# Vision block, attention stage: spread of value heads moved to GpSimd, copies of turned values moved forward on ScalarE, filler products on TensorE

## The chip, the core and the metric

The kernel runs on one core of a Trainium2 chip. The metric is the device time of one execution in microseconds. A core has TensorE (matrix products, PE in the profile), VectorE (DVE), ScalarE (ACT), GpSimd (POOL) and SyncE (SP), each with an instruction stream of its own; they meet at semaphores only. TensorE writes to PSUM (eight banks), the other data lie in SBUF.

## What is computed

A transformer block on 64 small images of 64 x 64 x 3: patch embedding to 16 tokens and a class token each (64 x 17 tokens of 192 values), layer norm, quantised attention with 12 heads of 16 values, then a mixture of 8 experts with one expert for each token. Cut to the part that the change touches:

```python
y = x @ fq_weight(w_qkv).T + b_qkv
y, _ = fq_act(y)                       # one scale over all of y
q, k, v = ...                          # 64 images, 12 heads, 17 tokens, 16 values
attn = jnp.einsum('bhnd,bhmd->bhnm', q, k) * attn_scale
attn, s_attn = fq_act(attn)            # one scale over all scores
attn = int_log_softmax(attn, s_attn)   # powers of two
o = jnp.einsum('bhnm,bhmd->bhnd', attn, v)
o, _ = fq_act(o)                       # one scale over all of o
```

`fq_act` rounds to 8 bits with a scale made of the minimum and the maximum over the whole tensor. So the work stops three times for a maximum over all partitions, which GpSimd makes.

## The kernel before

The engines' programs are written out by hand, each in its own block of the kernel, and the order in them is the order of execution. Twelve heads go as two groups of six (`g` 0 and 1; `HG = 6`); scores are made for seven images at once (`GI = 7`, ten groups `G`), values are turned for ten images at once (`VB = 10`, seven steps a head group, 14 in all; steps 6 and 13 have four images).

**Scores.** TensorE multiplies masked queries with keys that are spread into blocks, one block for each head (L582, 64 products for each head group, of 102 columns). Before them it turns the tokens for the router (L558) and multiplies them (L568). The first part of group 0 waits for `k_exp_ready` 1, the second (from `GH = 4`) for 2, group 1 for 3 and for `k_exp_ready_a`. VectorE takes row maxima and minima of each of five banks of scores (L1001, L1002), reduces them (L925) and asks GpSimd for the maximum over the partitions (L397). From that VectorE makes scales and the constants of the integer softmax in some twenty tiny instructions (L932 to L1029), while ScalarE makes one rounded bound (`bound`, L1390) and scales the scores out of PSUM (L1444 to L1449, which announce `attn_scaled`). VectorE's L1044 waits for two of those and for its own constants.

**Values.** `v_ready` tells that the rounded keys and values `kv_t` are there (L992). "Spreading" one head is one instruction over all 1088 tokens with a 0/1 mask as scale: it writes `v_exp_t` (`spread`, L298 on VectorE, L1419 on ScalarE). VectorE spreads heads 0 to 2 of group 0 and later head 3, in its wait for GpSimd; ScalarE spreads heads 4 and 5 and all six of group 1. TensorE then turns `v_exp_t` (L598) into three banks of PSUM in rotation (5, 6, 7); step n waits until the copy of step n - 3 is done. ScalarE copies each step to `v_exp` (`v_out(n)`, L1432). Copies 0 and 1 lie behind the scaling of the scores, 2 to 4 inside the softmax, 5 to 13 after its last Exp.

**Softmax.** It runs over 120 groups of 17 in two halves: VectorE subtracts the maxima (L1044, L1046), ScalarE makes quotients and powers (L1455, L1459), VectorE the polynomial (L1050 to L1058), ScalarE Ln and Exp (L1469, L1472, each with a table load; Exp announces `y0_ready`), VectorE rounds to powers of two in three parts (L1079 to L1087, `p_ready`).

**Products with values.** TensorE turns probabilities (`turn_probs`, L608) and multiplies (`attend`, L615, of 17 columns). ScalarE and, for the last part, VectorE copy the turned probabilities (L290). VectorE takes the maxima of the results (L885, L886), and L925 and L397 make the third maximum.

GpSimd's queue in this stretch holds nothing but the three maxima, each behind a wait for `stat_ready`.

The function `warm(n)` issues n products of 128 x 128 on ones whose result nobody reads; it is called with 36 at the start and with 28 before the tokens are sorted.

## Time and profile before

| | |
|---|---|
| median of 3 runs | 263.22 us (263.05 to 263.8) |
| the profiled execution | 262.76 us, span of its instructions 261.0 us |
| TensorE (PE) busy | 195.2 us, 75% of the span |
| VectorE (DVE) busy | 168.3 us, 64% |
| ScalarE (ACT) busy | 115.0 us, 44% |
| GpSimd (POOL) busy | 43.3 us, 17% |
| chain that ended last | PE 51%, DVE 19%, ACT 15%, DMA 5%, issue 5%, POOL 3% |

Times in the profile count from the start of the span. An engine's busy time counts overlapping instructions once, so the duration of one TensorE product is longer than the distance from one to the next; the time of a row that merges several, divided by their number, gives that distance. The chain is followed back from the last instruction to what released each step.

### The profile page before, as it was taken

The numbers are of one execution on the slowest core, as the hardware profiler recorded it, in microseconds if no ns is written. First come the engines' busy times: TensorE is split into PE (matmuls) and PEld (weight loads), VectorE is DVE, ScalarE is ACT, GpSimd is POOL, SyncE is SP. The second block draws the span as 40 slices with busy tenths as digits, with TensorE's granted clock in tenths as the row PEclk, the third lists the DMA queues.
The fourth block names the chain that finished last, engine by engine and source line by source line (L and its number), as shares of the span: only waits on it lengthen the run. The fifth ranks groups of instructions, "written<-read, shape, count | busy, mean of one in ns | idle before, by whom it ended". The sixth has DMA issues, their size and how long they took to land.

```text
span 261.0 us, 4399 instructions
## 1 busy us (share of the span) xinstructions
PE 195.2 (75%) x1523; PEld 176.3 (68%) x1524; DVE 168.3 (64%) x439; ACT 115.0 (44%) x158; POOL 43.3 (17%) x64
## 2 busy tenths in 40 slices
PE   3899776969969944237963232988799999999990
PEld 3799753645668944236961132987799999999990
DVE  0286856796879989999967998942344444344221
ACT  1459082774588799997106420005221322222210
POOL 8301021000000000000000003581113213113112
PEclk9999975986965555555555555799999999999997
DMA  6979999920000000000007400024300000000000
GB/s 251 328 203 217 209 222 301 328 87 0 3 0 1 3 0 0 0 3 0 3 0 233 135 0 3 32 77 121 122 3 18 21 15 6 1 15 15 30 5 0
DMA packets 15519, 19.64 MB, mean 75 GB/s; under 512 B 1319, under 2 KB 13288, under 8 KB 15248
## 3 DMA queue, kind: packets, MB, share of 16 engines
q1 hardware_dynamic: 12944, 17.00, 23.8%
q0 software_dynamic: 1184, 1.69, 2.0%
q10 hardware_dynamic: 1376, 0.75, 1.1%
q8 instruction: 9, 0.15, 0.2%
q14 instruction: 6, 0.05, 0.1%
HBM read 16.14 MB, written 4.03 MB: 77 GB/s over the span
## 4 chain that ended last, share of the span: by engine, by line
PE 51%; DVE 19%; ACT 15%; DMA 5%; issue 5%; POOL 3%; DVEq 0%; POOLq 0%; ACTq 0%
PE ps L707 14%; PE ps L718 11%; PE ps L534 7%; PE ps L481 5%; PE ps L615 4%; ACT area_d L1432 4%; DMA area_a<-in_x_dram 3%; POOL slots L412 2%; PE ps L582 2%; ACT area_c L1352 2%; PE ps L469 2%; DVE area_c L298 2%; ACT area_c L1356 2%; DVE small L885 2%; DVE area_a L957 2%
## 5 line engine op out<-in xcount | busy, mean ns | idle before, releaser
L707 PE MATMUL ps<-area_a 96*128 96x128 f32 (+1 forms) x384 | 45.7, 274 | 1.2 <-issue 0.7
L707 PEld LDWEIGHTS ps<-area_a 96*128 96x128 f32 (+1 forms) x384 | 44.2, 191 | 1.7 <-issue 1.0
L718 PE MATMUL ps<-w_sb,area_a 128*128 x192 | 33.7, 326 | 0.0
L718 PEld LDWEIGHTS ps<-w_sb,area_a 128*128 128x128 f32 x192 | 30.9, 190 | 0.0
L534 PE MATMUL ps<-area_c,w_t 96*96 96x512 bf16 (+1 forms) x108 | 23.6, 388 | 6.7 <-DVE area_c L879 6.7
L1520 ACT ACTIVATE area_a<-ps 128x768 f32<-128x768 f32 x16 | 13.0, 810 | 35.3 <-PE ps L707 35.3
L422 POOL DMA_INDIRECT out_dram<-area_a x16 | 17.7, 1104 | 62.2 <-DVE area_a L1246 62.2
L1241 DVE TENSOR_TENSOR area_a<-ps,area_c 128x192 f32<-128x192 f32 x16 | 5.7, 357 | 29.5 <-PE ps L718 29.5
L598 PE MATMUL ps<-identb,area_a 96*102 96x96 bf16 x128 | 12.4, 288 | 15.9 <-ACT area_d L1432 13.7
L534 PEld LDWEIGHTS ps<-area_c,w_t 96*96 96x96 bf16 x108 | 12.6, 146 | 17.1 <-DVE area_c L879 7.5
L598 PEld LDWEIGHTS ps<-identb,area_a 96*102 96x102 bf16 x128 | 11.5, 204 | 16.8 <-ACT area_d L1432 14.0
L481 PE MATMUL ps<-area_d,area_a 128*128 128x192 f32 x96 | 18.3, 344 | 1.2 <-ACT area_a L1312 1.2
L481 PEld LDWEIGHTS ps<-area_d,area_a 128*128 128x128 f32 x96 | 16.6, 202 | 1.5 <-DVE area_a L768 1.4
L1364 ACT ACTIVATE area_a<-ps,small 96x512 f32<-96x512 f32 (+1 forms) x18 | 10.9, 645 | 12.7 <-PE ps L534 12.7
L1234 DVE COPY area_a<-w_sb 97x768 f32 x16 | 9.2, 577 | 11.1 <-issue 8.9
L397 POOL PARTITION_ALL_REDUCE small<-small x3 | 1.3, 417 | 91.1 <-DVE small L925 91.1
L1513 ACT COPY area_a<-ps 96x256 f32<-96x256 f32 x16 | 5.9, 368 | 23.2 <-PE ps L694 23.2
L582 PE MATMUL ps<-area_c,area_a 96*119 96x102 bf16 x128 | 13.5, 304 | 2.2 <-DVE area_c L298 2.0
L582 PEld LDWEIGHTS ps<-area_c,area_a 96*119 96x119 bf16 x128 | 13.0, 219 | 2.6 <-DVE area_c L298 2.6
L885 DVE TENSOR_REDUCE small<-area_a 96x1 f32<-96x512 f32 (+2 forms) x18 | 11.6, 644 | 3.9 <-ACT area_a L1364 3.4
L886 DVE TENSOR_REDUCE small<-area_a 96x1 f32<-96x512 f32 (+2 forms) x18 | 11.6, 642 | 0.0
L1432 ACT COPY area_d<-ps 102x960 bf16<-102x960 bf16 (+1 forms) x14 | 11.5, 886 | 0.0
(233 smaller groups left out, 359.6 us busy)
## 6 DMA issues: line engine op xcount, KB each, us to landing
w_sb<-in_L_ffn_W_dram SPq DMA_DIRECT2D x2, 2304.0 KB
w_sb<-in_L_ffn_W_dram SPq DMA_DIRECT2D x6, 768.0 KB, 11.7
area_a<-in_x_dram SPq DMA_DIRECT2D x2, 1536.0 KB, 10.2
slots<-area_c SPq DMA_DIRECT2D x1, 1568.0 KB, 8.1
area_a<-slots SPq DMA_DIRECT2D x1, 1176.0 KB, 8.3
area_c<-in_L_ffn_b_dram SPq DMA_DIRECT2D x1, 768.0 KB, 8.9
area_d<-in_L_tok_W_dram ACTq DMA_DIRECT2D x1, 576.0 KB, 10.4
area_d<-in_L_attn_w_qkv_dram SPq DMA_DIRECT2D x1, 432.0 KB, 9.6
```

The lines of the kernel that those rows point to most:

```text
L422: pool.indirect_dma_start(out=out_rows, out_offset=bass.IndirectOffsetOnAxis(ap=slot_row[:, t:t + 1], axis=0), in_=y_out[k], in_offset=Non ...
L481: mm = pe.matmul(ps[:, 4 + j % 2, 0:C], x_t[j % 2][:, k, :], tokw_sb[:, k, :], start=k == 0, stop=k == KC - 1)
L534: mm = pe.matmul(ps[0:HALF, bank, col:col + b - a], w_t[:, k, c * HALF:(c + 1) * HALF], x_part[0:HALF, q, k, a:b], start=n == 0, stop=n == 5)
L582: mm = pe.matmul(ps[0:R, G // 2, (G % 2) * 2 * M + g * M:(G % 2) * 2 * M + (g + 1) * M], qmask[0:HALF, g, b, :], k_exp[0:HALF, g, b, :, :] ...
L598: mm = pe.transpose(bank_b(5 + n % 3)[0:M, (b - b0) * HALF:(b - b0 + 1) * HALF], v_exp_t[0:HALF, g, b, :, :], identb[0:HALF, 0:HALF])
L707: mm = pe.matmul(ps[:, 2 * k + f // 3, (f % 3) * 128:(f % 3 + 1) * 128], w1_tile[k][0:p, c, f * 128:(f + 1) * 128], xg_t[k][0:p, c, :], st ...
L718: mm = pe.matmul(ps[:, 4 + k, 0:C], h_t[k][:, f, :], w2_sb[:, bass.ds(e, 1), f, :], start=f == 0, stop=f == FC - 1)
L885: mark(v.tensor_reduce(stat[p, 0, 1 + i:1 + i + n], values, AX.X, ALU.max))
L886: mark(v.tensor_reduce(stat[p, 1, 1 + i:1 + i + n], values, AX.X, ALU.min, negate=True))
L1364: act.activation(y_sb[h96, c, a:b], ps[h96, bank, col:col + b - a], ACT.Identity, bias=bq_col[h96, c:c + 1], scale=w_scale[h96, c:c + 1]). ...
L1432: act.copy(v_exp[0:M, g, b0:b0 + m, :], bank_b(5 + n % 3)[0:M, 0:m * HALF].rearrange("p (b c) -> p b c", c=HALF)).then_inc(v_exp_ready, 1)
L1520: act.activation(h_t[k].rearrange("p (a f) t -> p a (f t)", a=2), ps[:, 2 * k:2 * k + 2, 0:FH], ACT.Gelu).then_inc(h_ready, 1)
```

## The change

Values of head group 1 are spread by GpSimd, one instruction a head, three before the second maximum and three behind it, with a semaphore of its own, `v_exp_t_ready_p`. ScalarE spreads heads 3 to 5 of group 0, VectorE 0 to 2. `kv_t` moves to the end of its area. ScalarE copies steps 0 to 4 of the turned values before the bound of the scores, 5 and 6 behind the two powers, 7 and 8 ahead of the second Ln, and 9 to 13 after the last Exp. Fillers: 20 behind the products of L568, 6 ahead of the second part of group 0, 24 ahead of group 1, 60 once `y0_ready` is 2, and 12 between the turning of probabilities and the first products with values.

```diff
-        kv_t = part(area_d, 0, [4, T], BF16)
+        kv_t = part(area_d, RD - 2 * T, [4, T], BF16)
...
-        K_HEADS, V_HEADS = 4, (3, 4)
+        K_HEADS, V_HEADS = 4, 3
...
-            for i in range(3):
+            def maximum_of(i):
                 pool.wait_ge(stat_ready, i + 1)
                 pool.partition_all_reduce(gout, gin, 128, RMAX).then_inc(all_max, 1)
+
+            def value_blocks(heads):
+                for h in heads:
+                    pool.tensor_scalar(v_exp_t[0:HALF, 1, :, h, :], kv_t[0:HALF, 3, :].rearrange("p (b n) -> p b n", n=N),
+                                       head_mask[0:HALF, h:h + 1], None, ALU.mult).then_inc(v_exp_t_ready_p, 1)
+
+            maximum_of(0)
+            pool.wait_ge(v_ready, 1)
+            value_blocks(range(HG // 2))
+            maximum_of(1)
+            value_blocks(range(HG // 2, HG))
+            maximum_of(2)
...
-            def warm(n):
+            def warm(n, bank=WARM_BANK):
 
                 for _ in range(n):
-                    pe.matmul(ps[:, WARM_BANK, 0:128], ones_b[:, :], ones_b[:, :], start=True, stop=True)
+                    pe.matmul(ps[:, bank, 0:128], ones_b[:, :], ones_b[:, :], start=True, stop=True)
...
             mm.then_inc(lg0_psum, 1)
-
+            warm(20, 0)
 
             for g in range(2):
                 for G in range(NG):
 
+                    if (g, G) in ((0, GH), (1, 0)):
+                        warm(6 if g == 0 else 24)
...
             pe.wait_ge(lg0_ready, 1)
-            pe.wait_ge(v_exp_t_ready, 2)
+            pe.wait_ge(v_exp_t_ready, 1)
             for g in range(2):
-                pe.wait_ge(v_exp_t_ready_a, g + 1)
+                if g == 0:
+                    pe.wait_ge(v_exp_t_ready_a, 1)
+                else:
+                    pe.wait_ge(v_exp_t_ready_p, HG)
...
+            pe.wait_ge(y0_ready, 2)
+            warm(60, 0)
             pe.wait_ge(v_exp_ready, NV)
             pe.wait_ge(p_ready, 1)
             turn_probs(0)
             turn_probs(1)
+            warm(12, 0)
             pe.wait_ge(pt_ready_a, 2)
...
-            spread(v.tensor_scalar, v_exp_t, kv_t, 2, 0, 0, B, range(V_HEADS[0]), v_exp_t_ready, mark)
+            spread(v.tensor_scalar, v_exp_t, kv_t, 2, 0, 0, B, range(V_HEADS), v_exp_t_ready, mark)
...
-            over_all(5, 2, lambda: spread(v.tensor_scalar, v_exp_t, kv_t, 2, 0, 0, B, range(*V_HEADS), v_exp_t_ready, mark))
+            over_all(5, 2)
...
-            spread(scaled, v_exp_t, kv_t, 2, 0, 0, B, range(V_HEADS[1], HG), v_exp_t_ready_a, mark)
-            spread(scaled, v_exp_t, kv_t, 3, 1, 0, B, range(HG), v_exp_t_ready_a, mark)
+            spread(scaled, v_exp_t, kv_t, 2, 0, 0, B, range(V_HEADS, HG), v_exp_t_ready_a, mark)
...
+            for n in range(5):
+                v_out(n)
             bound(q_a, 2)
...
-            v_out(0)
-            v_out(1)
             for i in range(2):
...
                                bias=exp_c[0:R], scale=-8388608.0).then_inc(power_ready, 1)
-                if i == 0:
-                    v_out(2)
+                v_out(5 + i)
 
             for i in range(2):
                 if i == 1:
-                    v_out(3)
-                    v_out(4)
+                    v_out(7)
+                    act.wait_ge(v_exp_t_ready_p, HG)
+                    v_out(8)
                 act.wait_ge(e_ready, i + 1)
...
-            for n in range(5, 14):
+            for n in range(9, 14):
                 v_out(n)
```

## Rows read from the trace of the kernel before

**Rows 1.** The page, TensorE's granted clock in 40 slices of 6.5 us, tenths:
```profile
PEclk9999975986965555555555555799999999999997
```

**Rows 2.** Chain of work in order of time: start us, us, what:
```profile
85.09 5.86 PE ps L582 x56
...
92.53 0.49 DVE small L1002
...
93.51 0.53 POOL small L397
...
98.19 1.29 DVE area_c L1044
...
114.27 6.85 ACT area_d L1432 x9
...
121.94 1.22 ACT area_a L290 x2
...
136.76 0.18 DVE small L925
```

**Rows 3.** Busy time by stretch: PE, PEld, DVE, ACT, POOL, clock, DMA:
```profile
88.00:90.00 2.00, 2.00 (x23) 2.00 (x22) 2.00 (x5) 2.00 (x3) 0.00 (x0) 0.50 0.00 0
...
166.00:168.00 2.00, 2.00 (x14) 2.00 (x13) 2.00 (x10) 0.00 (x0) 1.69 (x2) 0.99 0.15 50
```

**Rows 4.** Timeline of TensorE: start us, us, engine, line, operation, shapes, count:
```profile
70.97 0.96 PE L568 MATMUL ps<-ws_sb,area_c 96*128 96x8 f32 x8
...
75.06 0.99 PE L568 MATMUL ps<-ws_sb,area_c 96*128 96x8 f32 x4 [0.58 <-ACT area_c L1395]
...
77.46 3.04 PE L582 MATMUL ps<-area_c,area_a 96*119 96x102 bf16 x28 [1.40 <-DVE area_c L298]
...
81.11 10.62 PE L582 MATMUL ps<-area_c,area_a 96*119 96x102 bf16 x100 [0.61 <-DVE area_c L298]
...
162.22 3.15 PE L438 MATMUL ps<-ones_b 128*128 128x128 bf16 x28
```

**Rows 5.** Timeline around the second maximum, ScalarE and VectorE:
```profile
86.32 9.13 ACT L1419 ACTIVATE area_a<-area_d,small 96x1088 bf16<-96x1088 bf16 x8 [2.17 <-DVE area_d L992]
86.32 1.39 DVE L298 TENSOR_SCALAR area_a<-area_d,small 96x1088 bf16<-96x1088 bf16 x3
...
90.97 0.58 DVE L1001 TENSOR_REDUCE row_max<-ps 119x24 f32<-119x408 f32 x1 [0.33 <-PE ps L582]
...
95.35 0.37 ACT L1390 ACTIVATE small<-small 128x1 f32<-128x1 f32 x1
...
96.91 0.68 ACT L1447 ACTIVATE area_c<-ps,small 119x408 f32<-119x408 f32 x1
```

**Rows 6.** Timeline ahead of the second Ln:
```profile
108.14 1.80 ACT L1432 COPY area_d<-ps 102x960 bf16<-102x960 bf16 x2
108.59 1.28 DVE L1058 SCALAR_TENSOR_TENSOR area_c<-area_a,small,area_c 119x1020 f32<-119x1020 f32 x1
```

**Rows 7.** Timeline of the probabilities and the products with values:
```profile
119.33 1.22 DVE L1087 SCALAR_TENSOR_TENSOR area_a<-area_a 119x1020 bf16<-119x1020 f32 x1
...
121.16 1.24 PE L608 MATMUL ps<-identb,area_a 119*102 119x119 bf16 x10 [1.08 <-ACT area_d L1432]
...
126.39 5.26 PE L615 MATMUL ps<-area_a,area_d 102*96 102x17 bf16 x64
...
128.28 0.58 DVE L1087 SCALAR_TENSOR_TENSOR area_a<-area_a 119x408 bf16<-119x408 f32 x1
...
132.16 0.41 DVE L290 COPY area_a<-ps 102x476 bf16<-102x476 bf16 x1 [1.81 <-PE ps L608]
```

**Rows 8.** GpSimd: one group by line, then the timeline at 157 to 159 us:
```profile
L377 POOL MEMSET area_a<- 128x1392 f32 (+1 forms) x5 | 6.7, 1369 | 15.1 <-PE ps L481 12.6 <-PE ps L469 2.5
...
157.14 2.22 POOL L406 TENSOR_TENSOR pay<-rstd,pow_e 128x6 f32<-128x6 f32 x2 [8.25 <-DVE rstd L1159]
...
158.85 0.29 DVE L1172 SCALAR_TENSOR_TENSOR area_a<-area_a,small,lg 128x72 f32<-128x72 f32 x1
```

More of the change, by code:

```diff
@@ L231, in vit_tower @@
         qmask_zero, k_ready, k_exp_ready, k_exp_ready_a = (sem(n) for n in ("qmask_zero", "k_ready", "k_exp_ready", "k_exp_ready_a"))
-        v_ready, s_psum, v_exp_t_ready, v_exp_t_ready_a, v_psum, v_exp_ready = (sem(n) for n in (
-            "v_ready", "s_psum", "v_exp_t_ready", "v_exp_t_ready_a", "v_psum", "v_exp_ready"))
+        v_ready, s_psum, v_exp_t_ready, v_exp_t_ready_a, v_exp_t_ready_p, v_psum, v_exp_ready = (sem(n) for n in (
+            "v_ready", "s_psum", "v_exp_t_ready", "v_exp_t_ready_a", "v_exp_t_ready_p", "v_psum", "v_exp_ready"))
         attn_scaled, xi_ready, q_ready, e_ready, y0_ready, power_ready, p_ready, pt_psum, pt_ready_v, pt_ready_a, av_psum = (sem(n) for n in (
```

## The prediction

> **What bounds the kernel now.** I began with the page. Its clock line [rows 1] shows TensorE mostly at 2.4 GHz to about 72 us and again from about 166 us, and at 1.2 GHz all the time between, which is where this change works. Everything before 76 us and after the end of the attention is left alone, so I read only that stretch, first with the chain of work in order of time [rows 2]. It goes: scores on TensorE (L582) to about 91.7; the last maxima on VectorE; the all-reduce on GpSimd at 93.51; a string of tiny VectorE instructions until L1044 at 98.19; the softmax, handed to and fro between VectorE and ScalarE, to 114.27; nine copies of turned values on ScalarE (L1432) to 121.12; turning of probabilities, products with values; the last maxima on VectorE, and the maximum of them (L925) at 136.76. I call 98.19, 114.27 and 136.76 the three marks, and sum the change by them. After the third nothing of the change is left.
>
> **Part 1: fillers ahead of the scores.** The last product of L568 starts its group at 75.06 and is over at 76.05; the scores of head group 0 begin at 77.46, and go at 0.104 us each, 5.86 us for 56 [rows 2, 4]. The change puts 20 fillers before them, 6 before group 0's second part, 24 before group 1. A filler costs 0.107 us at 1.2 GHz (28 in 3.15 less a tail of 0.15) [rows 4], and I take half at 2.4 GHz, as the products of L568 do: 8 in 0.96 at 70.97, at the high clock, 4 in 0.99 at 75.06, at the low one [rows 4]. 20 of them cover 76.05 to 78.2, 0.75 us past the start of today's scores. Group 0's 28 products then end at 81.1; that costs nothing, since today TensorE is through at 80.5 and starts its next 36 only at about 81.1, when the keys are there.
> What follows hangs on the clock. What rows show: it rose at 166.0, 3.8 us after 28 fillers had begun [rows 3, 4]; it did not rise in 6.6 us of back-to-back scores, as in the stretch from 88 to 90, wholly busy at 0.50 [rows 3]. Here 20 fillers are followed by 28 scores, 6 fillers, 36 scores, 24 fillers: more filler than has raised it in the trace, but with scores between.
> (a) If it is up by about 82: 6 fillers and 36 scores at 0.052 end at 83.4, 24 fillers take 1.35 and end at 84.8, and group 1 starts as today at 85.09, when k_exp is ready. Its 64 products end at 88.5 instead of 91.73. VectorE then is the bound: its three heads of values end at 87.7, its ten reductions of 0.49 (1.0 for a pair) [rows 2] follow without a gap, and the wait of 0.33 for TensorE at 90.97 is gone [rows 5]. Mark 1: -0.3, and -0.4 with the short waits around it.
> (b) If it rises only within the 24 fillers: group 0 ends at 85.4, the fillers at 87.7, group 1 at 91.1. VectorE can begin its first pair at 88.55, 0.9 later than today, less the 0.33 that it no longer waits. Mark 1: +0.5.
> (c) If it doesn't rise: the fillers end at 87.9, the scores at 94.6, 2.8 late, and Part 2 adds 1.5.
> I take (a): the three groups of fillers are 5.4 us of them within 12 us.
>
> **Part 2: ScalarE's order.** ScalarE does 8 heads of values in 9.13 us, 1.14 each, from 86.32 [rows 5]. It now does 3, to 89.75, and 5 copies of turned values (0.86 each, from 6.85 us for seven long and two short ones [rows 2]) ahead of its bound (L1390), which starts at 95.35 today [rows 5]. From the bound to the end of L1447, which L1044 waits for, is 2.24 us [rows 5]; L1044 starts at 98.19, so the bound may start as late as 95.9 for nothing. In case (a) TensorE turns values from 88.5, the copies run from 89.8 to 94.3: hidden, by 1.6 us. In (b) they end at 96.3, against a limit of 96.4: just hidden. In (c) TensorE starts to turn at 94.6, each step of turn and copy goes at 0.94, and the last copy ends at 100.3; the limit there is 98.7: +1.6. Queued behind these waits for v_psum on ScalarE are the bound and all scaling of the scores, and VectorE waits for that.
> Between marks 1 and 2 ScalarE has three long copies today (number 2 between the two halves, 3 and 4 ahead of the second Ln); it gets three long ones and one short one (numbers 5, 7, 8 and 6). The short one, 4 images of 10, lies ahead of the Ln table load, where ScalarE is the chain: +0.45. Copies 3 and 4 end at 109.94, VectorE's L1058, which Ln waits for, at 109.87 [rows 6], so no slack there absorbs it. Mark 2 in case (a): -0.4 + 0.45 = 0, that is 114.3.
> Early waits for values: copy 7 needs GpSimd's six heads turned; it is called for at about 108.
>
> **Part 3: GpSimd's six heads.** No row shows such an instruction there. The low end is its memset, five of them with 4 x 1392 + 2048 elements in 6.7 us [rows 8], which gives 0.96 us for 1088; the high end adds the fixed cost of its other arithmetic, 1.1 us (2.22 for two, of 6 and 3 columns) [rows 8]: 2.1 us. I take 1.3, near the memset, since one operand streams. GpSimd starts at 86.35; the all-reduce that is queued behind the first three is called for at 93.4, so they may cost 2.35 each before VectorE waits: free at both ends. The other three run from 94.0 to 98, or to 100.3 at the high end, and are wanted at about 108: free. kv_t moves to the far end of area_d, so that copies don't overwrite it; that costs nothing, as nothing else lives there then. VectorE loses its fourth head (0.5 us), which lies in its wait for the all-reduce: 0.
> The Trainium skill (GPSIMD Engine Reference, section 3.1) gives 1.8 cycles for an element in a well-unrolled loop, an estimate of 1.6 us a head, and by that too nothing waits. No row here shows it.
>
> **Part 4: the tail of copies and the fillers ahead of the probabilities.** After mark 2, nine copies (6.85 us) hold the start of L608, at 121.16, though the first probabilities are there at 120.55 (end of L1087) [rows 2, 7]. Five stay: 4 x 0.86 + 0.45 = 3.9 us, so values are ready at mark 2 + 3.9. TensorE, having turned the last values after the second of these copies, starts 60 fillers at mark 2 + 2.2. All at 1.2 GHz they take 6.4 us; if the clock rises after 3.8 us, as at 162 us, 36 take 3.8 and 24 take 1.35, together 5.2. I take 5.5: turning starts at mark 2 + 7.7, that is 0.8 later than today (114.27 to 121.16 is 6.9). Turning 10 (half a microsecond), the two copies (1.2 [rows 2]) and 12 fillers inside that wait bring the first products with values to +9.4. At 1.2 GHz the 96 products before the last part cost 0.082 each (5.26 / 64 [rows 7]), at 2.4 GHz 0.042. The products have 17 columns, and the clock may fall under them: it fell in the slice from 71.8 under small products [rows 1]. I take two thirds at the high rate: 2.7 + 2.6 + 0.5 for turning 6 = 5.8, hence +15.3. The last probabilities come at +14.6 (end of L1087 at 128.86 [rows 7]).
> Today VectorE's copy of the last turned probabilities waits 1.81 us for TensorE, runs from 132.16 to 132.57, and L925 follows at 136.76 [rows 7, 2]: 4.2 for six reductions, 0.3 of it waiting. Then: the turning at +15.3, the copy at +15.9 to +16.3 (VectorE has done the first two reductions by then), then 4.2 as today, and 0.4 more of waiting for the last products: +20.9. Today mark 3 lies at +22.5. Part 4: -1.5. Bounds: if TensorE is through before +14.6, VectorE alone is left, eight reductions of 0.65 and the copy, 14.6 + 5.2 + 0.4 = 20.2, or -2.3; if the clock never rises there, turning starts at +8.7, products at +11, everything is 2.1 later than today: +2.1.
>
> **Sum.** Mark 1 -0.4, mark 2 +0.45, mark 3 -1.5: -1.45 us on the profiled execution's 262.76 us (span 261.0, 1.8 around it), 261.3. That execution is 0.46 below the median of 263.22, so I give 261.8 for the median. The forecast case's own range is 260.6 to 262.9: Part 4's best end of 0.8 more below; above, the clock rising 2 us later and a third less of the late gain.
>
> **Rivals.**
> R1, the clock rises only within the 24 fillers, case (b). For it: scores of 102 columns stand between the fillers, and they alone raised nothing. Sum +0.5 + 0.45 - 1.5 = -0.55: 262.7.
> R2, it does not rise before the scores are through, case (c): +2.8 + 1.6 + 0.45 - 1.5 = +3.4: 266.6. Against it speak 24 fillers in a row, near the 28 that did it at 162; for it, that they are shorter than the 3.8 us which that took. It decides once the second group's scores start later than 86.
> R3, slower, GpSimd holds VectorE. The two heads' spreads start at the same time on both engines (86.32), and GpSimd's second three start with the tiny VectorE instructions that follow the all-reduce (93.51, 0.53 [rows 2]), all on the chain. If each VectorE instruction there has to let a GpSimd one finish, two or three of 1.1 to 1.3 us are waited for: +2.5 in the middle of 0 to 3.9, hence 264.3. It hurts from the point where GpSimd's three run at all beside VectorE's string. Against it: L1172 at 158.85, with two SBUF operands, took 0.29 while GpSimd was in L406 (157.14 to 159.36) [rows 8]. That is few elements.
> The Trainium skill (SBUF — State Buffer, Who interferes with whom) says that VectorE's second port pair is GpSimd's only one and is locked for a whole instruction, the other side waiting. By that rule R3 holds; the row does not show it.
> R4, the late fillers do not do what they are for: the clock rises late and falls before the products, which gives Part 4 some +1.5 in place of -1.5: 264.8.
>
> **Chances.** Forecast 0.46, R1 0.16, R2 0.14, R3 0.15, R4 0.09. To hold 8 in 10 the range takes in all but R2 and the far end of R3: 260.5 to 265.3. A difference of 0.3%, 0.8 us, is about what a measurement of this kernel can tell from none. Faster by more: most of the forecast case and a third of R1, 0.44. Within: the rest of both and the low end of R3, 0.22. Slower: R2, R4 and most of R3, 0.34.
>
> **What would show it.** The clock at 1.00 from 82 to 89 and scores ending near 88.5 prove (a); L1001 starting after 88.5 proves (b) or (c). Copies 0 to 4 must end before the bound is called for. VectorE's three spreads in 1.4 us, and some 4.2 us from the all-reduce's end to L1044, disprove R3. L608 should start 7 to 8 us after the second Exp, and the maxima end 21 us after it. I am wrong most cheaply on the clock: every filler costs 0.1 us of TensorE if it stays low.

## The result: 272.29 us, slower, and the profile after

The changed kernel takes 272.29 us (median of 4 runs, 272.21 to 273.71) beside 263.13 for the kernel before on the same chip: a ratio of 1.0386, interval 1.0295 to 1.0476. Forecast were 261.8 us and at most 265.3. The profiled execution took 272.21 us (span 270.5), 9.45 more than the 262.76 of before. Medians here are over all runs of a kernel, while ratios and their intervals leave out its slow runs, those over 1.5% above its fastest (in the last kernel below these are 3 of 12, and with them its ratio would be 0.994 instead of 0.991). The source lines of the kernel after have moved: L397 is still the all-reduce, L401 is GpSimd's new instruction; L925 is now L945, L1044 to L1058 are L1064 to L1078, L582 is L596, L598 is L615, L608 is L625, L615 is L632, L1432 is L1451.

The three marks of the prediction divide the difference. A fourth point, `v_ready`, closes off what lies before the change's first effect on VectorE.

| us | before | after | difference |
|---|---|---|---|
| `v_ready` | 86.28 | 85.28 | -1.00 |
| from there to mark 1 (first L1044, now L1064) | 11.91 | 20.00 | +8.09 |
| to mark 2 (end of the last Exp) | 16.08 | 20.89 | +4.81 |
| to mark 3 (L925, now L945, of the third maximum) | 22.49 | 20.56 | -1.93 |
| the rest of the execution's time | 126.00 | 125.48 | -0.52 |

The first and the last line differ by up to 2 us between profiled executions of kernels that are alike there. The three in the middle repeat within 0.2 us in kernels that are alike in them and whose clock rises at the same place, so below I read those three first and the totals second.

**The chain after**, the same view as [rows 2]: start, duration, what.

```profile
85.40 9.56 POOL area_a L401 x3
95.19 5.56 issue
100.75 0.37 POOL small L397
101.19 7.05 issue
108.24 3.24 POOL area_a L401
111.48 7.36 POOL area_a L401 x2
118.89 1.11 PE ps L615 x10
120.02 0.88 ACT area_d L1451
```

In [rows 2] GpSimd stood in this stretch with one piece of 0.53 us. Now it holds the whole of 85.4 to 118.8: six heads, the all-reduce, and two pieces called "issue", in which it waits for nothing that the profile shows.

**GpSimd's timeline**: start, duration, engine, line, operation, shapes, count, and in brackets the idle time before it.

```profile
69.70 0.37 POOL L397 PARTITION_ALL_REDUCE small<-small  x1 [24.68 <-DVE small L945]
85.40 9.56 POOL L401 TENSOR_SCALAR area_a<-area_d,small 96x1088 bf16<-96x1088 bf16 x3 [15.33 <-DVE area_d L1012]
100.75 0.37 POOL L397 PARTITION_ALL_REDUCE small<-small  x1 [5.79 <-issue]
108.24 10.60 POOL L401 TENSOR_SCALAR area_a<-area_d,small 96x1088 bf16<-96x1088 bf16 x3 [7.12 <-issue]
```

**VectorE's timeline** of the same kernel, against [rows 5] and [rows 6]:

```profile
85.32 2.31 DVE L298 TENSOR_SCALAR area_a<-area_d,small 96x1088 bf16<-96x1088 bf16 x3
...
92.70 0.17 DVE L945 TENSOR_REDUCE small<-small 128x2 f32<-128x12 f32 x1
...
106.59 0.75 DVE L1066 TENSOR_SCALAR area_c<-area_c,small 119x1020 f32<-119x1020 f32 x1
...
108.57 1.54 DVE L1066 TENSOR_SCALAR area_c<-area_c,small 119x1020 f32<-119x1020 f32 x1
...
112.65 2.07 DVE L1078 SCALAR_TENSOR_TENSOR area_c<-area_a,small,area_c 119x1020 f32<-119x1020 f32 x1
...
115.95 2.07 DVE L1075 SCALAR_TENSOR_TENSOR area_a<-area_c,small 119x1020 f32<-119x1020 f32 x1
```

**Mark 1, +8.09.** VectorE's three spreads take 2.31 instead of 1.39, which makes the maximum's input 0.46 later counted from `v_ready` (7.42 against 6.96; 0.92 more in the spreads, less the scores that no longer hold VectorE up). The input is there at 92.87. GpSimd is in its heads until 94.96, 3.19 each, which is 2.0 later than the all-reduce would have started by the kernel before (0.27 behind the start of L945). Then it sits idle for 5.79: together +7.78. The all-reduce itself takes 0.16 less than in that execution, and the string to L1064 is 4.16 against 4.15. 0.46 + 7.78 - 0.16 + 0.01 = 8.09.

**Mark 2, +4.81.** Three VectorE instructions of the softmax are 0.79 longer than their like (1.54 against 0.75, 2.07 twice against 1.28), one for each head that GpSimd runs beside them: 2.37. ScalarE's second Ln then starts at 121.80 and not at 119.33, where VectorE had its input ready: +2.47. Between the two, copies 7 and 8 wait for TensorE, which waits for the sixth head, ready at 118.84 because GpSimd paused 7.12 us ahead of three heads of 3.5. This splits the time by its order, not by its causes. Copy 8 lies ahead of the second Ln in ScalarE's queue, so the Ln would have started at 121.80 with an undisturbed VectorE too; and the all-reduce waited for GpSimd's heads longer than for its input. From `v_ready` to the end of the sixth head, 33.56 us, GpSimd's queue sets the pace: 20.16 of heads, 12.91 in the two pauses, 0.37 of all-reduce and 0.12 until the first head. An estimate from these numbers: without the pauses the sixth head would end at about 105.9, before ScalarE calls for copy 7 (at 115.8 here, so at 110.0 with the first pause gone). ScalarE's timeline shows the wait:

```profile
89.62 4.40 ACT L1451 COPY area_d<-ps 102x960 bf16<-102x960 bf16 x5 [0.82 <-PE ps L615]
...
120.02 1.88 ACT L1451 COPY area_d<-ps 102x960 bf16<-102x960 bf16 x2 [4.21 <-PE ps L615]
121.80 1.06 ACT L1488 ACTIVATE area_c<-area_c 119x1020 f32<-119x1020 f32 x1
```

**The fillers** did what they were put in for. TensorE's timeline, then its clock by stretches of 2 us (the number before the last two):

```profile
75.17 2.29 PE L450 MATMUL ps<-ones_b 128*128 128x128 bf16 x20
...
84.08 3.75 PE L596 MATMUL ps<-area_c,area_a 96*119 96x102 bf16 x64 [0.44 <-DVE area_c L298]
...
128.31 5.86 PE L450 MATMUL ps<-ones_b 128*128 128x128 bf16 x60
134.01 0.69 PE L625 MATMUL ps<-identb,area_a 119*102 119x119 bf16 x10
...
137.57 3.33 PE L632 MATMUL ps<-area_a,area_d 102*96 102x17 bf16 x64
```

```profile
78.00:80.00 2.00, 1.92 (x29) 1.74 (x27) 1.96 (x8) 2.00 (x2) 0.00 (x0) 0.85 0.00 0
...
132.00:134.00 2.00, 2.00 (x28) 2.00 (x26) 1.93 (x4) 0.00 (x0) 0.00 (x0) 0.69 0.00 0
...
140.00:142.00 2.00, 2.00 (x26) 1.90 (x23) 1.93 (x6) 0.00 (x0) 0.00 (x0) 0.51 0.00 0
```

The first scores already end at the high clock, group 1's 64 are through 2.55 us behind `v_ready` instead of 5.45, and the 64 products that took 5.26 [rows 7] take 3.33. Mark 3 is 1.93 nearer to mark 2.

**What stood in the trace all along.** The view by source line lists sequencer records that the timeline leaves out. For the kernel before:

```profile
L397 POOLq MODIFY_POOL_CONFIG  x2: 18/18/18, 44.9 to 45.0; - x2
...
L406 POOLq MODIFY_POOL_CONFIG  x2: 83/83/83, 148.8 to 148.9; - x2
```

and for the kernel after:

```profile
L397 POOLq MODIFY_POOL_CONFIG  x6: 6/8/18, 45.0 to 119.1; - x6
...
L401 POOLq MODIFY_POOL_CONFIG  x4: 82/83/83, 70.0 to 101.1; - x4
```

A pair of these stands wherever GpSimd's queue goes from arithmetic to the all-reduce or back. Before, the pair at 45 was followed by some 25 us in which GpSimd had nothing to do, the one at 148.8 by 8.25 [rows 8]. After, these two lines have five pairs, at 45, 70, 95.2, 101.1 and 119. Those at 95.2 and 101.1 have work queued right behind; the other three are followed by 15 us and more without work. So the one at 70.0 cost nothing: it was over when `v_ready` came, 15.3 us later.

### The profile page after: what moved, and what is told of

It reads as the page before. It is cut to its first block, busy times and chain, and to the rows that moved or that the text cites. A ratio compares the mean times of both kernels' runs of the same rounds, so it can differ in the third digit from the quotient of the medians.

```text
span 270.5 us, 4652 instructions
## 1 busy us (share of the span) xinstructions
PE 191.5 (71%) x1645; PEld 174.1 (64%) x1646; DVE 171.1 (63%) x438; ACT 109.5 (40%) x153; POOL 62.8 (23%) x70
## 4 chain that ended last, share of the span: by engine, by line
PE 43%; DVE 22%; POOL 10%; issue 10%; ACT 8%; DMA 6%; DVEq 0%; POOLq 0%; ACTq 0%
PE ps L727 14%; PE ps L738 11%; POOL area_a L401 7%; PE ps L546 7%; PE ps L493 5%; DMA area_d<-in_L_tok_W_dram 4%; POOL slots L424 2%; ACT area_c L1372 2%; DVE area_c L298 2%; DVE small L905 2%; DVE small L906 2%; ACT area_c L1376 2%; PE ps L481 1%; DVE area_a L977 1%; DVE area_c L899 1%
## 5 line engine op out<-in xcount | busy, mean ns | idle before, releaser
L615 PE MATMUL ps<-identb,area_a 96*102 96x96 bf16 x128 | 10.0, 251 | 30.7 <-POOL area_a L401 25.3
L615 PEld LDWEIGHTS ps<-identb,area_a 96*102 96x102 bf16 x128 | 9.1, 165 | 31.5 <-POOL area_a L401 25.4
L546 PE MATMUL ps<-area_c,w_t 96*96 96x512 bf16 (+1 forms) x108 | 22.5, 376 | 8.3 <-DVE area_c L899 8.3
L401 POOL TENSOR_SCALAR area_a<-area_d,small 96x1088 bf16<-96x1088 bf16 x6 | 20.2, 3368 | 22.4 <-DVE area_d L1012 15.3
L450 PE MATMUL ps<-ones_b 128*128 128x128 bf16 x186 | 17.6, 279 | 4.3 <-POOL smalli L373 4.3
L450 PEld LDWEIGHTS ps<-ones_b 128*128 128x128 bf16 x186 | 16.6, 133 | 3.9 <-POOL smalli L373 3.9
L493 PE MATMUL ps<-area_d,area_a 128*128 128x192 f32 x96 | 17.1, 328 | 1.6 <-DMA area_d<-in_L_tok_W_dram 1.6
L493 PEld LDWEIGHTS ps<-area_d,area_a 128*128 128x128 f32 x96 | 15.4, 190 | 1.9 <-issue 1.8
L397 POOL PARTITION_ALL_REDUCE small<-small x3 | 1.1, 372 | 58.7 <-DVE small L945 52.9
L1451 ACT COPY area_d<-ps 102x960 bf16<-102x960 bf16 (+1 forms) x14 | 11.6, 897 | 5.0 <-PE ps L615 5.0
L905 DVE TENSOR_REDUCE small<-area_a 96x1 f32<-96x512 f32 (+2 forms) x18 | 11.6, 647 | 2.2 <-ACT area_a L1384 1.7
```

The lines of the kernel that those rows point to most:

```text
L401: pool.tensor_scalar(v_exp_t[0:HALF, 1, :, h, :], kv_t[0:HALF, 3, :].rearrange("p (b n) -> p b n", n=N), head_mask[0:HALF, h:h + 1], None, ...
L450: pe.matmul(ps[:, bank, 0:128], ones_b[:, :], ones_b[:, :], start=True, stop=True)
L493: mm = pe.matmul(ps[:, 4 + j % 2, 0:C], x_t[j % 2][:, k, :], tokw_sb[:, k, :], start=k == 0, stop=k == KC - 1)
L546: mm = pe.matmul(ps[0:HALF, bank, col:col + b - a], w_t[:, k, c * HALF:(c + 1) * HALF], x_part[0:HALF, q, k, a:b], start=n == 0, stop=n == 5)
L615: mm = pe.transpose(bank_b(5 + n % 3)[0:M, (b - b0) * HALF:(b - b0 + 1) * HALF], v_exp_t[0:HALF, g, b, :, :], identb[0:HALF, 0:HALF])
L905: mark(v.tensor_reduce(stat[p, 0, 1 + i:1 + i + n], values, AX.X, ALU.max))
```

## The experiments

Theory A says that changing over costs GpSimd 5.8 to 7.1 us each way, whatever the size of the instruction. Its rival says that the idle time belongs to the long heads, which have something to finish (or hold something) before the all-reduce can run. Apart from these stand the price of a head, what a head takes from VectorE, and what the fillers bring. Kernels without mention are edits of the kernel before.

**One small instruction ahead of the second maximum.** 6 columns from a tile that has been there since the start:

```diff
                 pool.wait_ge(stat_ready, i + 1)
+                if i == 1:
+                    pool.tensor_scalar(spare[0:HALF, 0:6], head_mask[0:HALF, :], head_mask[0:HALF, 0:1], None, ALU.mult)
                 pool.partition_all_reduce(gout, gin, 128, RMAX).then_inc(all_max, 1)
```

> The kernel before, with one GpSimd tensor_scalar of 96 x 6 put between the wait for the second maximum's input and its all-reduce; nothing uses its result, all else is as before. Theory A (going over from ordinary arithmetic to the all-reduce costs GpSimd a pause that no row shows, 5.8 us in the changed kernel): L397 starts 6 us later than before, some 99.5 instead of 93.5, and the kernel takes 5.5 to 6.5 us more, about 269. Theory B (the changed kernel lost its time to the length of the heads and to the port that GpSimd shares with VectorE; a tiny instruction has neither): 0.1 to 0.4 us more.

```profile
93.03 0.50 POOL L399 TENSOR_SCALAR spare<-small 96x6 f32<-96x6 f32 x1 [22.45 <-DVE small L928]
99.51 0.37 POOL L400 PARTITION_ALL_REDUCE small<-small  x1 [5.99 <-issue]
```

268.6 us, ratio 1.0241 (1.0148 to 1.0334). Half a microsecond of work brings 5.99 of idle time; from `v_ready` to mark 1 is 18.24 instead of 11.91, so 6.33 more (the medians differ by 5.1, a little less than expected). The idle time needs no long instruction: the rival is out.

**The same with a memset.**

```diff
+                if i == 1:
+                    pool.memset(spare[0:HALF, 0:6], 0.0)
```

> The same as tiny_late with a memset of 96 x 6 in place of the tensor_scalar. The trace of before has a memset (L400) 0.2 us behind an all-reduce. Theory A: a memset is at home in both states, no pause, at most 0.3 us more than before. If every ordinary instruction causes the pause: 5.5 to 6.5 us more.

```profile
91.75 0.40 POOL L399 MEMSET spare<- 96x6 f32 x1 [21.52 <-DVE small L928]
91.83 0.47 POOL L400 PARTITION_ALL_REDUCE small<-small  x1
```

262.43 us, 0.9996 (0.9956 to 1.0037). No idle time: it is not any instruction ahead of the all-reduce, it is this kind.

**The same with an affine select**, asking whether whatever reads data is of that kind:

```diff
+                if i == 1:
+                    pool.affine_select(out=spare[0:HALF, 0:6], in_=head_mask[0:HALF, :], compare_op=ALU.is_ge, ...)
```

> The same as tiny_late with an affine_select of 96 x 6 in place of the tensor_scalar. If only memset is at home beside the all-reduce, and this needs the other code: L397 6 us late and 5.5 to 6.5 us more, as tiny_late. If it is arithmetic (tensor_scalar, tensor_tensor) alone that goes over: no change. I expect the former, with 6 in 10.

```profile
93.17 0.39 POOL L399 TENSOR_SCALAR_AFFINE_SELECT spare<-small 96x6 f32<-96x6 f32 x1 [22.40 <-DVE small L928]
93.56 0.32 POOL L400 PARTITION_ALL_REDUCE small<-small  x1
```

263.54 us, 1.0016 (0.9989 to 1.0043). I had given the idle time the better chance, and it did not come. Reading data does not decide; the select goes with the all-reduce, multiplication by a scalar does not.

**All six heads behind the second maximum**, an edit of the kernel after:

```diff
             maximum_of(0)
-            pool.wait_ge(v_ready, 1)
-            value_blocks(range(HG // 2))
             maximum_of(1)
-            value_blocks(range(HG // 2, HG))
+            pool.wait_ge(v_ready, 1)
+            value_blocks(range(HG))
```

> The changed kernel with all six GpSimd heads behind the second maximum. Theory A: the pause ahead of the all-reduce is gone, so mark 1 comes 11.5 to 12 us behind v_ready, 8 earlier than in the changed kernel; the six heads start 7 us after the all-reduce and end 7 + 6 x 3.4 = 27.5 us after it, at about 121 instead of 118.8, so the second Ln and mark 2 come 2 us later than in the changed kernel. Total 274, slower than the changed kernel by 1 to 3. Rival (the loss is the heads beside VectorE before the maximum): much of the 8 us comes back, total 265 to 268.

```profile
92.96 0.35 POOL L397 PARTITION_ALL_REDUCE small<-small  x1 [22.00 <-DVE small L944]
100.27 20.27 POOL L401 TENSOR_SCALAR area_a<-area_d,small 96x1088 bf16<-96x1088 bf16 x6 [6.96 <-issue]
```

274.43 us, 1.0478 (1.0376 to 1.058) of the kernel before. Mark 1 is back at 11.29 behind `v_ready`: all of the +8.09 lay in what stood ahead of the all-reduce. But 6.96 of idle time and 20.27 of heads come before the second Ln, and mark 2 is at +30.41 instead of +20.89. From `v_ready` to mark 3 this is 62.3 us, the kernel after 61.5, the kernel before 50.5. Neither of the two places tried in the queue, around the second maximum or behind it, helps.

**What a head costs GpSimd, and which part of its form.** Four instructions of 1088 elements one after the other, in GpSimd's idle time at the start: as in the change (strided, bf16), contiguous bf16, contiguous f32, and f32 with a constant as the scalar.

```diff
...
+            for i, (out_, in_) in enumerate(((out_b[0:HALF, :, 0, :], src_b[0:HALF].rearrange("p (b n) -> p b n", n=N)),
+                                             (out_c[0:HALF], src_b[0:HALF]), (out_f[0:HALF], src_f[0:HALF]))):
+                pool.tensor_scalar(out_, in_, head_mask[0:HALF, 0:1], None, ALU.mult).then_inc(spare_done, 1)
+                pool.wait_ge(spare_done, i + 1)
+            pool.tensor_scalar(out_f[0:HALF], src_f[0:HALF], 2.0, None, ALU.mult).then_inc(spare_done, 1)
```

> The kernel before with four GpSimd instructions in its idle time at 12 to 24 us, on zeros: the head's form (64 runs of 17 bf16, written with a stride), the same 1088 bf16 elements in one run, 1088 float32 elements in one run, and the latter with a constant in place of the mask column. Only their durations are of interest. If the strided pattern makes the 3.2 us, the second form takes 1.1 to 1.6 us; if it is the cost of an element, the first two take the same. If the mask column costs, the last form is faster than the third. I expect all near 2.9 ns an element.

The view of the first three's line gives their shortest, median and longest duration in ns; then the timeline:

```profile
L394 POOL TENSOR_SCALAR area_a<-area_a,small x3: 3037/3037/3128, 11.4 to 17.7; 96x1088 bf16<-96x1088 bf16 x2, 96x1088 f32<-96x1088 f32 x1
```

```profile
11.39 9.39 POOL L394 TENSOR_SCALAR area_a<-area_a,small 96x1088 bf16<-96x1088 bf16 x3
20.87 2.99 POOL L396 TENSOR_SCALAR area_a<-area_a 96x1088 f32<-96x1088 f32 x1
```

The strided one took 3.13 us, the two contiguous ones 3.04, the fourth 2.99. Type, stride and the scalar's kind make no difference worth having: it is some 2.8 ns an element (3.04 / 1088), against 0.88 for the memset of [rows 8]. This kernel ran once, at 260.73 us, so the total says nothing.

**What heads take from VectorE.** GpSimd's three heads behind the second maximum alone, written to unused space (`kv_t` moved as in the change); only copy 8, after the last Exp, waits for them.

```diff
                 pool.partition_all_reduce(gout, gin, 128, RMAX).then_inc(all_max, 1)
+                if i == 1:
+                    for h in range(3):
+                        pool.tensor_scalar(spare[0:HALF, :, h, :], kv_t[0:HALF, 3, :].rearrange("p (b n) -> p b n", n=N),
+                                           head_mask[0:HALF, h:h + 1], None, ALU.mult).then_inc(spare_done, 1)
```

> The kernel before with three more GpSimd instructions of the form of the changed kernel's heads behind the second all-reduce; they write where nobody reads (kv_t lies at the end of its area for them, ScalarE waits for them before copy 8). They run beside VectorE's long softmax instructions, with no all-reduce waiting. Theory C (each GpSimd instruction holds up VectorE once by 0.8 us, as L1066, L1075 and L1078 were held in the changed kernel): three such delays, mark 2 later by 2.0 to 2.5 us, total 265 to 265.8. By a lock for the whole instruction: 3 x 3.2, minus what overlaps, 6 us and more. By no contention: under 0.5 us.

GpSimd's timeline, then VectorE's:

```profile
100.54 10.88 POOL L402 TENSOR_SCALAR area_a<-area_d,small 96x1088 bf16<-96x1088 bf16 x3 [6.89 <-issue]
```

```profile
101.09 1.54 DVE L1052 TENSOR_SCALAR area_c<-area_c,small 119x1020 f32<-119x1020 f32 x1
...
105.18 2.07 DVE L1064 SCALAR_TENSOR_TENSOR area_c<-area_a,small,area_c 119x1020 f32<-119x1020 f32 x1
...
108.47 2.07 DVE L1061 SCALAR_TENSOR_TENSOR area_a<-area_c,small 119x1020 f32<-119x1020 f32 x1
```

264.35 us beside 262.43, 1.006 (1.0034 to 1.0086). Mark 2 comes 18.46 behind mark 1 instead of 16.08: +2.38, the same three delays of 0.79 as in the kernel after. So three heads beside VectorE cost this much by themselves, where nobody waits for what they write. In the kernel after the same 2.37 lies hidden behind the late sixth head. GpSimd is slowed too: beside VectorE a head takes up to 4.11 us (in the kernel after), alone 3.0 to 3.1.

**GpSimd's heads made nearly free.** An edit of the kernel after in which one memset over group 1's values replaces all six heads, so the changeovers go too. The values of head group 1 are zeros in this kernel, so its output is wrong.

```diff
             pool.wait_ge(v_ready, 1)
-            value_blocks(range(HG // 2))
+            pool.memset(part(area_a, B * HG * N // 2, [B * HG * N // 2])[0:HALF], 0.0).then_inc(v_exp_t_ready_p, HG)
             maximum_of(1)
-            value_blocks(range(HG // 2, HG))
             maximum_of(2)
```

> The changed kernel with the spreading of the six heads of group 1 left out: one memset on GpSimd fills their blocks with zeros, so half of the values are zero and the output is not the reference's. Everything else of the change is in: the fillers, the early copies, kv_t's place. It shows what the change would be worth if GpSimd's part were as cheap as the prediction had it. The prediction's other steps: mark 1 11.3 to 11.5 us behind v_ready, mark 2 16.4 to 16.6 behind mark 1, mark 3 20.5 to 20.9 behind mark 2; together 1.5 to 2.2 us less than before, about 261. If there is a loss besides GpSimd's, the total stays at or above the kernel before.

```profile
85.59 2.82 POOL L406 MEMSET area_a<- 96x3264 f32 x1 [15.34 <-DVE area_d L1011]
```

```profile
85.50 4.10 DVE L298 TENSOR_SCALAR area_a<-area_d,small 96x1088 bf16<-96x1088 bf16 x3
```

263.72 us, 1.0005 (0.9969 to 1.0041): the loss of 9 us is gone, but no gain is left. VectorE's three spreads took 4.10 instead of 1.39; it stood still for 2.7 of the memset's 2.82 us. That put mark 1 at 13.98 behind `v_ready`. So I moved the memset behind the spreads:

```diff
             pool.wait_ge(v_ready, 1)
+            pool.wait_ge(v_exp_t_ready, 1)
             pool.memset(part(area_a, B * HG * N // 2, [B * HG * N // 2])[0:HALF], 0.0).then_inc(v_exp_t_ready_p, HG)
```

> free_heads again (group 1's values are zeros, the output is not the reference's), with GpSimd's memset behind VectorE's three spreads instead of beside them. In free_heads the three spreads took 4.10 us instead of 1.39 while the memset of 2.82 us ran, and mark 1 came 2.5 us late. If the memset held VectorE up because both wanted the shared port, VectorE's reductions out of PSUM, which are now its company, aren't held: spreads 1.4 us, mark 1 at 11.2 to 11.4 us behind v_ready, and the kernel takes 1.5 to 2.3 us less than before. If any VectorE instruction waits for a GpSimd one, mark 1 stays at 14.

```profile
87.77 2.81 POOL L407 MEMSET area_a<- 96x3264 f32 x1 [16.79 <-DVE area_a L298]
```

```profile
86.23 1.39 DVE L298 TENSOR_SCALAR area_a<-area_d,small 96x1088 bf16<-96x1088 bf16 x3
88.47 0.58 DVE L1021 TENSOR_REDUCE row_max<-ps 119x24 f32<-119x408 f32 x1 [0.85 <-PE ps L596]
```

TensorE's clock there, the number before the last two:

```profile
86.00:88.00 2.00, 2.00 (x26) 2.00 (x24) 1.59 (x4) 1.77 (x2) 0.23 (x1) 0.62 0.00 0
```

260.69 us, 0.9912 (0.9876 to 0.9949), some 2.1 us under the 262.82 beside it. The reductions out of PSUM, at 0.57 each, don't feel the memset. Marks: 12.26, 16.38, 20.56. The first is about 1 us later than I expected, and the 0.85 of waiting says why: in this execution the clock stood at 0.50 until about 87.5, through all three groups of fillers, and rose only as group 1's scores began (at 87.49). The program's fillers are the same as in the kernel after, where it rose before 80; what decides between the two I have not found.

**The fillers taken out** of the kernel after, all 122, the rest as it is:

```diff
-            warm(20, 0)
...
-                    if (g, G) in ((0, GH), (1, 0)):
-                        warm(6 if g == 0 else 24)
...
-            pe.wait_ge(y0_ready, 2)
-            warm(60, 0)
...
-            warm(12, 0)
```

> The changed kernel without any of its fillers (20, 6, 24, 60, 12). By the two traces mark 1 (L1044 of before) hangs on GpSimd, not on the scores, so the first 50 fillers are worth nothing here: mark 1 some 20 us behind v_ready as with them, or 0.3 more. The last 72 are worth what lies between mark 2 and mark 3: 20.6 us with them; without them TensorE stays at 1.2 GHz, but the values are ready 4 us after mark 2 and the first probabilities at 6.3, so 21.5 to 22. Theory: 1 to 1.5 us slower than the changed kernel, about 273.5. If the fillers themselves cost the change its time: faster than the changed kernel by several us.

275.02 us, 1.0506 (1.0404 to 1.0608) of the kernel before. Mark 1 moves by 0.22 (20.22 against 20.00), mark 3 by 1.48 (22.04 against 20.56); the 64 products take 5.26 again. So without fillers the copies that were moved from the tail bring 0.45 (22.49 to 22.04), and the clock the other 1.48. The marks together move by 1.7, somewhat more than the 1 to 1.5 expected, and the median by 2.7.

**The fillers alone.** First those ahead of the scores:

```diff
+            warm(20, 0)
...
+                    if (g, G) in ((0, GH), (1, 0)):
+                        warm(6 if g == 0 else 24)
```

> The kernel before with only the fillers ahead of the scores (20, 6, 24); nothing on GpSimd or in ScalarE's order is changed. Theory of the prediction, case (a), which the changed kernel's trace bears out (64 scores in 3.75 us at the high clock): mark 1 comes 0.3 to 0.4 us earlier than before, measured from v_ready, and VectorE is the bound there; the kernel takes 0 to 0.5 us less, not to be told from no change. Rival, the clock is not up in many executions: up to 3 us slower.

262.82 us, 1.0028 (1.0002 to 1.0054). Group 1's scores are through 2.56 behind `v_ready`, and mark 1 is at +11.46, 0.45 earlier than before; ahead of mark 2 0.2 is given back. The total is in the scatter of the rest: the interval lies just above 1, the marks gain 0.2. Then fillers in the tail of copies as well, where TensorE otherwise turns values and waits for ScalarE:

```diff
+                    if n == 8:
+                        pe.wait_ge(attn_scaled, 3)
+                        warm(36, 0)
+                    if n > 8:
+                        warm(4, 0)
...
+            warm(12, 0)
```

> The kernel before with the fillers ahead of the scores and others that keep TensorE busy in its wait between steps 7 and 8 of the turning of values (36), 4 ahead of each of steps 9 to 13, and 12 ahead of the first products with values. Theory: the gain of the last part needs a fast clock alone, not GpSimd's heads. With the clock up, turned probabilities and products end before the last probabilities are there, and mark 3 comes 20.2 to 21 us behind mark 2 instead of 22.5; with mark 1 the kernel takes 1.5 to 2.5 us less, about 261. Rival: the fillers between the steps hold up the copies, the clock doesn't rise since turning goes between, and the kernel is 1 to 3 us slower.

```profile
114.00:116.00 2.00, 2.00 (x44) 2.00 (x43) 1.93 (x3) 2.00 (x4) 0.00 (x0) 1.00 0.00 0
118.00:120.00 2.00, 0.37 (x4) 0.37 (x5) 1.97 (x3) 1.58 (x3) 0.00 (x0) 0.82 0.00 0
120.00:122.00 2.00, 2.00 (x22) 2.00 (x21) 1.90 (x4) 1.21 (x2) 0.00 (x0) 0.50 0.00 0
```

262.98 us, 0.9985 (0.9949 to 1.0021). The clock rose in the 36, held through six turned steps with four fillers between them, and fell at about 119.3, in 1.7 us in which TensorE waited for the last copy. What was to profit came after it: mark 3 stayed at +22.67. The next kernel closes that hole:

```diff
-                        warm(4, 0)
+                        warm(6, 0)
...
+            warm(26, 0)
             pe.wait_ge(v_exp_ready, NV)
```

> both_fill with 6 in place of 4 fillers ahead of each of steps 9 to 13 and 26 more behind the last step, where TensorE waits for the last copy. In both_fill the clock rose in the 36 and fell in that wait, just ahead of the turning of probabilities. Theory: it now stays up; mark 3 comes 20.4 to 20.8 us behind mark 2, and with mark 1 0.45 earlier the kernel takes 1.8 to 2.4 us less than before. Rival: the fillers hold up the copies by as much as the clock gives back, no gain.

```profile
118.00:120.00 2.00, 1.96 (x36) 1.78 (x35) 1.97 (x3) 1.74 (x3) 0.00 (x0) 1.00 0.00 0
120.00:122.00 2.00, 1.63 (x32) 1.46 (x30) 1.93 (x3) 1.21 (x2) 0.00 (x0) 1.00 0.00 0
...
126.00:128.00 2.00, 2.00 (x33) 2.00 (x32) 1.86 (x7) 0.00 (x0) 0.00 (x0) 0.60 0.00 0
```

261.28 us, 0.991 (0.9877 to 0.9942): some 0.9% faster than the kernel before, with no work moved between engines at all. From `v_ready` to mark 3 it takes 48.3 us instead of 50.5. The clock holds until about 126.4, and mark 3 is at +20.55, as in the kernel after.

## Why the prediction was wrong, by its own steps

**What bounds the kernel, and the marks**: held. The chain went through GpSimd only where GpSimd was late.

**Part 1, the clock before the scores, case (a)**: held in the profiled execution. The clock was up at about 79, where (a) asked for 82. Mark 1 should move by -0.4; the fillers alone moved it by -0.45. Case (b), R1, occurs too: in the execution of the kernel with the late memset the clock rose at the end of the 24 fillers, and mark 1 came 0.35 later than before, where (b) has +0.5.

**Part 2, ScalarE's order**: held for copies 0 to 4, which ran from 89.62 to 94.02, before the bound could be called for. For the short copy ahead of the Ln table load I put +0.45; with GpSimd out of the way, mark 2 moved by 0.30 (16.38), and 0.22 of that the fillers ahead of the scores bring without any copy moved (16.30). What failed in this part is its last line, that copy 7 is called for at 108 and finds its heads: it got them at 118.84.

**Part 3, GpSimd's six heads, "free at both ends"**: the step that failed, three times over.
- The size. I bounded a head by 0.96 and 2.1 us, from the memset per element and the small arithmetic's fixed cost [rows 8], and took 1.3. It costs 3.0 to 3.1 alone, 3.2 to 3.5 on average beside VectorE. A memset reads nothing, and [rows 8] had no arithmetic of more than 6 columns, so neither row bounded the cost per element of the operation asked about. The high end was not an upper bound. The Trainium skill (GPSIMD Engine Reference, section 3.1), which I cited there, made it some 1.6 us; the measurement decides, and it is nearly twice that. At 3.19 the slack that I had worked out, 2.35 for each of the first three, is overdrawn by 2.5 us; 2.0 were measured, as the all-reduce's input was itself 0.46 later.
- The changeover, 5.8 us into the all-reduce and 6.9 to 7.1 out of it, which was in no term and no rival. It is the largest part of the loss. No row shown ahead of the prediction has it. The 8.25 us of idle time ahead of L406 [rows 8] end with L1159, which L406 waits for, so a changeover can hide in them; only the sequencer records under L406 and L397 point to it, and I had not read those. The Trainium skill (GPSIMD Engine Reference, Instruction dispatch) says that the first call to a freshly loaded GpSimd kernel pays an instruction load of about 6 us; into the all-reduce this case agrees with 5.8 to 6.0, and the way back shows 6.9 to 7.1.
- VectorE. "VectorE loses its fourth head: 0" was right, but the string was not free of GpSimd. R3 named this mechanism and put +2.5 on it, as two or three waits of 1.1 to 1.3. What the runs show is four waits, one of 0.92 in the spreads and three of 0.79 in the softmax: 3.3. The mechanism was right and its size near, but in the kernel after these waits lie beside GpSimd's own longer path, and R3 explains little of the 9 us. The Trainium skill (SBUF — State Buffer, Who interferes with whom) has the other side wait for a whole instruction. The memset shows that, 2.7 of its 2.82 us; the head does not, 0.8 to 0.9 of its 3.2 to 3.5.

In the prediction's terms: 7.8 of mark 1's +8.09 are overrun (2.0) and changeover (5.8). Of mark 2's +4.81 all is the second changeover and the long heads, net of what slack they found; without them R3 would still cost 2.37 of it (the kernel with three heads alone has +2.38).

**Part 4, the tail and the late fillers**: held, better than its terms. Turning at mark 2 + 7.7 was 7.84, mark 3 at +20.9 was 20.56; -1.93 for -1.5. I had the clock rise 3.8 us into the fillers; it rose 4.9 in, at about 133.2, and then held until 140.1, through most of the 64 products (137.57 to 140.90). R4 did not occur here, but its second half did in the first kernel with tail fillers.

**The sum.** With the heads taken out of the account (the kernel with the late memset), the change is worth 0.9912, about 2.1 us, where I had -1.45; its marks give -1.28, with mark 1 at +0.35 by the late clock, mark 2 at +0.30 and mark 3 at -1.93. The term put at nothing was worth some 12: from `v_ready` to mark 3 the kernel after takes 61.5 us, the one with the late memset 49.2 (12.26 + 16.38 + 20.56).

## What to carry to other kernels

Before work goes to an engine that is idle on paper, look at what its neighbours in the queue are: on GpSimd a multiplication by a scalar next to an all-reduce cost 5.8 to 7.1 us each way where work was queued right behind, and nothing where the queue was idle for 15 us or more (for tensor_tensor the traces show the same records, and 8.25 us of idle time sufficed); the idle time counts from the end of the previous instruction, not from when the work is wanted. Bound a cost by rows of the same kind of instruction and of like size; where there are none, the high end has to be left open, and one line of the trace by source (the sequencer's own records) says whether a hidden cost stands beside the rows one has. Where a change has several parts, a part that only wakes the clock can carry all of the gain: fillers alone, without a gap ahead of the products that are to profit, gave 0.9% here.

## What the hardware showed that I had not expected

- Changeover on GpSimd: 5.79 us (after heads of 3 us) and 5.99 us (after an instruction of 0.50 us) from a scalar multiplication to an all-reduce; 6.89, 6.96 and 7.12 the other way. Memset and affine select run next to the all-reduce without it; the memset also runs next to the multiplication without it (11.28 to 11.39 in the kernel with the four forms).
- GpSimd's multiplication by a scalar costs 2.8 ns an element, whether bf16 or f32, strided or not, scalar from memory or constant (3.13, 3.04, 3.04 and 2.99 us for 1088 elements).
- GpSimd and VectorE hold each other up by kind: a memset of 2.82 us held VectorE's three spreads for 2.7, a head holds one instruction for 0.8 to 0.9 (of its 3.2 to 3.5), and VectorE's reductions out of PSUM were not held by either (0.57 each, as before).
- TensorE's clock fell in 1.7 us of waiting behind six turned steps with four fillers between them, and held when the four became six and the wait was filled with 26. Which of the two edits kept it up was not tried apart.
